# Four of each half's sixteen products of y on ScalarE instead of three, and delta made in one visit to its activation table

## The chip, the cores and the metric

The kernel runs on one core of one Trainium2 chip. The metric is the device time of one execution in microseconds (us), from the first instruction to the last. A core has five engines that run their own instruction streams in order and wait for each other through semaphores: TensorE (PE in the rows; PEld is its weight load), VectorE (DVE), ScalarE (ACT), GpSimd (POOL) and SyncE (SP), which here only issues DMAs.

## The reference

One layer of a network on x of shape (2, 512, 64, 64), that is two images of 4096 tokens with 512 channels. A Mamba block (the mixer) is followed by a mixture of six experts.

```python
xz = xn @ in_proj_w.T;  xin, z = split(xz)              # 1024 inner channels each
xc = silu(depthwise_conv(xin, 4 taps) + conv_b)
dt, Bm, Cm = split(xc @ x_proj_w.T)                     # 32, 16 and 16 columns
delta = softplus(dt @ dt_proj_w.T + dt_proj_b)
# for every token t, inner channel d, state n (16 of them):
h[d, n] = exp(delta[d] * A[d, n]) * h[d, n] + delta[d] * u[d] * B[n]
y[d]    = sum_n h[d, n] * C[n]   + u[d] * D_skip[d]
x = x + ((y * silu(z)) @ out_proj_w.T)
...
x = x + experts(layernorm(x))
```

## The kernel before, in words

All arithmetic is float32. The mixer runs over 32 chunks of 256 tokens. A chunk's scan is cut into 32 units: unit = 16 * half + n, where a half is four tiles of 128 inner channels (4 x 256 = 1024 elements in a row of each partition) and n is one of the 16 states. I write `k` for the chunk that is scanned, `k + 1` for the one that is prepared under it, and `k - 1` for the one that is finished under it. Each engine's program is written out by hand: for each unit the unit's own step, then what is listed for that unit of the next and the last chunks. So every engine runs its list strictly in that order, and the table of unit numbers in the code is the schedule.

The steps of a unit:

- `decay` (ScalarE): exp(delta * A) for the unit into `da` in PSUM, 4 instructions. There are two `da` buffers (`DS`), so it can start when the scan two units back has ended.
- `inject` (GpSimd): the product delta * u * B into `dbh`, a copy that keeps a state, and a copy of the carried-in column. There are four `dbh` buffers (`HS`): `inject` of a unit waits until TensorE has turned the unit four before it.
- `scan` (VectorE): h = da * h + dbh, in place in `dbh`.
- `turn_h` (TensorE): eight transposes of the unit's h into `h_tok` in PSUM, of which there is one. It waits until the product of the unit before has read `h_tok`.
- the product of y: h_tok times the column C[n], with tokens on partitions. Most are `add_y` on VectorE (two instructions of 128x512 that multiply and add into `y_t`), issued one unit late (`LAG`), behind the scan of the next unit. The states in `BEGIN` are `first_y` on ScalarE (two plain products, into a tile of their own): n = 0 into `y_t`, the others into `y_x`, one tile per state, shared by the two halves.

When a half's 16 products are there, `turn_back` on TensorE transposes the parts of y back and sums them in PSUM (it adds u * D_skip too), `gate` on VectorE multiplies with silu(z), and `out_tile` projects. Under the scan the next chunk is prepared: `in_tile` (TensorE), `take_xin` and `make_tap` (ScalarE: conv input and the products of the taps), `add_tap` (GpSimd: twelve sums of taps a chunk), `silu_u` and `silu_z` (ScalarE, with a table load ahead and one behind), `dt_pair` (TensorE: two of delta's eight tiles into one bank), `soft` (ScalarE: softplus of them into `delta`, again between two table loads), `make_du` (GpSimd: delta * u of a half), `first_decay` and `make_carry` (GpSimd: what is carried into the chunk). `centre1`, `scale1`, `centre2`, `scale2` are the layer norms on VectorE.

Everything that TensorE makes besides h goes through `ring`, two banks of PSUM that are filled in turn in the order of `RING`: a product can start only when the one two places before it in this list has been read. A turn listed ahead of `turn_h` can so hold up `turn_h`.

After the mixer, `build_experts` runs. It is not touched by the change.

Of the kernel before, what the change touches and what calls it, by code (L numbers as in the profile page):

```python
# [39 lines left out]
BEGIN = (0, 11, 14)  # L40
# [29 lines left out]
        (MEAN1, 2), (Z23, 1), (X_PROJ, 1), (MEAN2, -1), (DT0, 1), (DT1, 1), (TB0, 0), (TURN_C, 1), (TB1, 0),  # L70
        (Z45, 1), (VAR1, 2), (DT2, 1), (DT3, 1), (Z67, 1), (VAR2, -1))
RING_FIRST = ((0, MEAN1), (0, VAR1), (0, XIN0), (0, XIN1), (0, XIN2), (0, XIN3), (0, Z01), (1, MEAN1), (0, Z23),
              (0, X_PROJ), (0, DT0), (0, DT1), (0, TURN_C), (0, Z45), (1, VAR1), (0, DT2), (0, DT3), (0, Z67),
              (1, XIN0), (1, XIN1), (1, XIN2), (1, XIN3), (1, Z01), (2, MEAN1), (1, Z23), (1, X_PROJ), (1, DT0),
              (1, DT1), (0, TB0), (1, TURN_C), (0, TB1), (1, Z45), (2, VAR1), (1, DT2), (1, DT3), (1, Z67))
# [22 lines left out]
def build_mixer(nc, w_in, w1_in, w1_loaded, early, early_in, r_in, x, vecs, ident_in, mean_in, wi_in, wo_in, wx_in, wdt_in, tsum, b_scr, x2_scr, tn_scr):  # L98
    with ExitStack() as ctx:
# [180 lines left out]
        def _(pool):  # L280
# [103 lines left out]
            for unit in range(UNITS):  # L384
                inject(0, unit)
                if unit == 2:
                    make_du(0, 1)
                elif unit == 4:
                    make_carry(0, 1)
                elif unit == 8:  # L390
                    add_tap(1, 0, 0)
                    add_tap(1, 0, 1)
                elif unit == 10:
                    add_tap(1, 0, 2)
                elif unit == 13:
                    add_tap(1, 1, 0)
                elif unit == 14:
                    add_tap(1, 1, 1)
                elif unit == 15:
# [3 lines left out]
                elif unit == 17:  # L403
                    add_tap(1, 2, 1)
                elif unit == 18:
                    add_tap(1, 2, 2)
                elif unit == 19:
                    add_tap(1, 3, 0)
                elif unit == 20:
                    add_tap(1, 3, 1)  # L410
                    add_tap(1, 3, 2)
                elif unit == 24:
                    keep_tail(2)
                elif unit == 25:
                    first_decay(1, 0)
                elif unit == 29:
                    make_du(1, 0)
                    make_carry(1, 0)

            for k in range(1, CHUNKS + 2):  # L420
                scans, prepare, normalize, finish, late = runs(k)
                for unit in range(UNITS):
                    if scans:
                        inject(k, unit)
                    if unit == 1:
                        if scans and not first_of_image(k):
                            first_decay(k, 1)
                    elif unit == 2:
                        if scans:
                            make_du(k, 1)  # L430
                    elif unit == 4:
                        if scans:
                            make_carry(k, 1)
                    elif unit == 8:
                        if prepare:
                            add_tap(k + 1, 0, 0)
                            add_tap(k + 1, 0, 1)
                    elif unit == 10:
                        if prepare:
                            add_tap(k + 1, 0, 2)  # L440
                    elif unit == 12:
                        if late:
                            sum_tokens(k - 2)
                    elif unit == 13:
                        if prepare:
                            add_tap(k + 1, 1, 0)
                    elif unit == 14:
                        if prepare:
                            add_tap(k + 1, 1, 1)
# [1288 lines left out]
```

## Time and profile before

| | |
|---|---|
| median of three runs | 5119.6 us (5119.27 to 5131.42) |
| the profiled execution, its own time | 5127.43 us |
| its span, from the first instruction to the last | 5125.6 us |
| first scan of the mixer starts | 70.04 us |
| last product of y of the mixer starts | 3666.41 us |
| mean granted TensorE clock | 0.972 |
| busy: TensorE, VectorE, ScalarE, GpSimd | 93%, 76%, 70%, 66% of the span |

The mixer takes the first 3.67 ms, the experts most of the rest. The busy shares are those of the whole span; the 40 slices of the page show all four engines at eight or nine tenths in the mixer, and TensorE alone so in the experts. So the shares in this table do not tell which engine sets the mixer's pace; the waits do.

### The profile page before, as it was taken

The numbers are of one execution on the slowest core, as the hardware profiler recorded it, in microseconds if no ns is written. First come the engines' busy times: TensorE is split into PE (matmuls) and PEld (weight loads), VectorE is DVE, ScalarE is ACT, GpSimd is POOL, SyncE is SP. The second block draws the span as 40 slices with busy tenths as digits, with TensorE's granted clock in tenths as the row PEclk, the third lists the DMA queues.
The fourth block names the chain that finished last, engine by engine and source line by source line (L and its number), as shares of the span: only waits on it lengthen the run. The fifth ranks groups of instructions, "written<-read, shape, count | busy, mean of one in ns | idle before, by whom it ended". The sixth has DMA issues, their size and how long they took to land. (4 is left out here: it accounts for less than half of the span.)

```text
span 5125.6 us, 73809 instructions
## 1 busy us (share of the span) xinstructions
PE 4743.5 (93%) x25011; PEld 3928.1 (77%) x25011; DVE 3896.7 (76%) x3682; ACT 3578.0 (70%) x7283; POOL 3394.4 (66%) x3845
## 2 busy tenths in 40 slices
PE   7899999999999999999999999998699999999999
PEld 5777777777777777777777777777588888888887
DVE  4999999999999999999999999999732222222221
ACT  7888888988888898888889888988422222222222
POOL 6999999999999999999999999999410000000000
PEclk8999999999999999999999999999799999999999
DMA  2111111111112111111211111111220101010110
GB/s 95 50 55 56 62 60 55 56 57 56 54 59 65 54 54 59 55 56 58 62 55 56 54 59 55 56 63 50 85 74 25 50 25 50 25 50 25 40 35 17
DMA packets 139310, 272.50 MB, mean 53 GB/s; under 512 B 12561, under 2 KB 46225, under 8 KB 138546
## 3 DMA queue, kind: packets, MB, share of 16 engines
q1 hardware_dynamic: 138936, 267.77, 16.3%
q8 instruction: 203, 3.33, 0.3%
q14 instruction: 171, 1.40, 0.1%
HBM read 216.86 MB, written 50.86 MB: 52 GB/s over the span
## 5 line engine op out<-in xcount | busy, mean ns | idle before, releaser
L361 POOL TENSOR_TENSOR dbh<-du,b_rep 128x1020 f32<-128x1020 f32 x1024 | 2415.2, 2359 | 63.0 <-PE h_tok L548 54.2
L1238 DVE TENSOR_TENSOR_SCAN dbh<-da,dbh 128x1024 f32<-128x1024 f32 x1024 | 2319.3, 2277 | 15.2 <-POOL dbh L364 7.8
L967 ACT ACTIVATE da<-delta,neg_a 128x255 f32<-128x255 f32 x4096 | 1702.8, 468 | 264.3 <-DVE dbh L1238 261.1
L548 PE MATMUL h_tok<-ident,dbh 128*128 128x128 f32 x8192 | 1170.7, 283 | 298.3 <-DVE y_t L1249 275.1
L548 PEld LDWEIGHTS h_tok<-ident,dbh 128*128 128x128 f32 x8192 | 941.9, 144 | 570.6 <-DVE dbh L1238 401.0
L1249 DVE SCALAR_TENSOR_TENSOR y_t<-h_tok,c_tok,y_t 128x512 f32<-128x512 f32 x1664 | 1151.7, 733 | 31.2 <-PE h_tok L548 31.1
L511 PE MATMUL ring<-xn,w_big 128*128 128x256 f32 x4096 | 1031.6, 396 | 8.1 <-ACT xn L869 4.4
L1598 DVE SCALAR_TENSOR_TENSOR g_lo<-g,wf,g_hi 128x512 fp32r<-128x512 f32 x256 | 194.3, 759 | 1068.4 <-ACT g_hi L1559 1068.4
L1555 ACT ACTIVATE g<-h_ps,early 128x512 f32<-128x512 f32 x256 | 176.3, 688 | 1014.4 <-PE h_ps L1503 1014.4
L511 PEld LDWEIGHTS ring<-xn,w_big 128*128 128x128 f32 x4096 | 785.0, 200 | 125.1 <-ACT delta L951 16.0
L325 POOL TENSOR_TENSOR cv<-cv,taps 128x512 f32<-128x512 f32 x384 | 491.3, 1280 | 51.1 <-ACT taps L897 38.9
L580 PE MATMUL ring<-zs,w_out 128*128 128x256 f32 x2048 | 494.6, 380 | 0.0
L580 PEld LDWEIGHTS ring<-zs,w_out 128*128 128x128 f32 x2048 | 375.2, 190 | 43.5
L1516 PE MATMUL acc<-g_hi,w_hi 128*128 128x512 f32 x1024 | 398.5, 389 | 0.5 <-DVE g_lo L1598 0.5
L1516 PE MATMUL acc<-g_lo,w_hi 128*128 128x512 f32 x1024 | 398.4, 389 | 0.0
L1516 PE MATMUL acc<-g_hi,w_lo 128*128 128x512 f32 x1024 | 398.4, 389 | 0.0
L897 ACT ACTIVATE taps<-xin,vec 128x256 f32<-128x256 f32 x768 | 340.8, 506 | 0.1
L1503 PE MATMUL h_ps<-t_hi,w_hi 128*128 128x512 f32 x1024 | 274.8, 390 | 0.9 <-DVE t_lo L1593 0.9
L1503 PE MATMUL h_ps<-t_hi,w_lo 128*128 128x512 f32 x1024 | 274.5, 390 | 0.0
L1503 PE MATMUL h_ps<-t_lo,w_hi 128*128 128x512 f32 x1024 | 273.7, 389 | 0.0
L1503 PEld LDWEIGHTS h_ps<-t_hi,w_hi 128*128 128x128 f32 x1024 | 192.6, 188 | 41.2 <-issue 1.3
L1516 PEld LDWEIGHTS acc<-g_hi,w_hi 128*128 128x128 f32 x1024 | 192.1, 188 | 40.9 <-DVE g_lo L1598 0.9
(124 smaller groups left out, 5177.4 us busy)
## 6 DMA issues: line engine op xcount, KB each, us to landing
b_rep<-b_scr SPq DMA_DIRECT2D x512, 256.0 KB, 3.2
x_t<-in_x SPq DMA_DIRECT2D x32, 512.0 KB, 4.6
x<-in_x SPq DMA_DIRECT2D x32, 512.0 KB, 4.6
x_scr<-x SPq DMA_DIRECT2D x32, 512.0 KB, 4.2
tn_scr<-d SPq DMA_DIRECT2D x32, 512.0 KB, 4.3
tn<-tn_scr SPq DMA_DIRECT2D x32, 512.0 KB, 6.7
x2t<-x_scr SPq DMA_DIRECT2D x32, 512.0 KB, 5.4
out<-x2t SPq DMA_DIRECT2D x16, 1024.0 KB, 5.1
```

The costliest lines, as they stand in the source:

```text
L325: pool.tensor_tensor(cv[:, d, :], cv[:, d, :], taps[:, j], ALU.add).then_inc(conv_step, 1)
L361: pool.tensor_tensor(slot[:, :, 1:T], du[:, half, :, 1:T], rep, ALU.mult)
L511: mm = pe.matmul(dst[:, tile * T:tile * T + T], w_in[:, kt, m * P:m * P + P], xn[:, kt, :], start=kt == 0, stop=kt == KT - 1)
L548: mm = pe.transpose(h_tok[:, ts, d * P:d * P + P], dbh[:, unit % HS, d, ts * P:ts * P + P], ident[:, :])
L580: mm = pe.matmul(dst[:, (m % 2) * T:(m % 2) * T + T], w_out[:, d, m * P:m * P + P], zs[:, c % 2, d, :], start=False, stop=d == DT - 1)
L897: last = act.activation(taps[:, j, tile, :], xin[:, d, j:j + T], ACT.Copy, scale=vec[:, V_CW + d * TAPS + j:V_CW + d * TAPS + j + 1])
L967: last = act.activation(da[:, unit % DS, d, 1:T], delta[:, k % 2, HT * half + d, 1:T], ACT.Exp, scale=neg_a[:, HT * half + d, n:n + 1])
L1238: dve.tensor_tensor_scan(h, da[:, unit % DS].rearrange("p a t -> p (a t)"), h, 0.0, ALU.mult, ALU.add).then_inc(h_ready, 1)
L1249: dve.scalar_tensor_tensor(acc, h_tok[:, ts, :], c_tok[:, k % 2, ts, n:n + 1], acc, ALU.mult, ALU.add).then_inc(y_added, 1)
L1503: mm = pe.matmul(h_ps[:, f % 4, :], w[:, kt, cols], t[:, parity, kt, :], start=i == 0, stop=i == len(terms) - 1)
L1516: mm = pe.matmul(acc[:, m, :], w[:, f, cols], t[:, f % 2, :], start=f == 0 and i == 0, stop=f == FT - 1 and i == 2)
L1598: dve.scalar_tensor_tensor(g_lo[:, f % 2, :], g[:, f % 2, :], wf[:, f, image:image + 1], g_hi[:, f % 2, :], ALU.mult, ALU.subtract).then_i ...
```

## The change

`BEGIN` gets a fourth state: n = 0, 10, 12, 14 in place of n = 0, 11, 14, in both halves. So two `add_y` in a chunk (one in each half) become `first_y`, `y_x` grows from two tiles to three, and each of the four `turn_back` in a chunk has four parts to transpose in place of three. `soft` makes all of delta in one visit at unit 25, where there were two visits at units 25 and 31; this needs all four `dt_pair` at unit 23, and `RING` changes with it. Many steps of the schedule move by a unit or some: on GpSimd `make_du` of the first half goes from unit 29 to 25, its second half from 2 to 4, `make_carry` of the second half from 4 to 10, both `first_decay` to the end of the chunk before, and the tap sums from units 8 to 20 to units 9 to 20 with four of them at unit 20.

```diff
-BEGIN = (0, 11, 14)
+BEGIN = (0, 10, 12, 14)
...
 RING = ((TB2, -1), (XIN0, 1), (TB3, -1), (XIN1, 1), (OUT01, -1), (XIN2, 1), (XIN3, 1), (OUT23, -1), (Z01, 1),
-        (MEAN1, 2), (Z23, 1), (X_PROJ, 1), (MEAN2, -1), (DT0, 1), (DT1, 1), (TB0, 0), (TURN_C, 1), (TB1, 0),
-        (Z45, 1), (VAR1, 2), (DT2, 1), (DT3, 1), (Z67, 1), (VAR2, -1))
+        (MEAN1, 2), (Z23, 1), (X_PROJ, 1), (MEAN2, -1), (DT0, 1), (DT1, 1), (DT2, 1), (DT3, 1), (TB0, 0),
+        (TURN_C, 1), (TB1, 0), (Z45, 1), (VAR1, 2), (Z67, 1), (VAR2, -1))
...
-            def soft(c, half):
+            def soft(c):
 
                 act.preload_act_table_set("softplus")
                 ge(act, da_ready, (c - 1) * UNITS)
                 ge(act, du_ready, (c - 1) * 2)
-                for q in (2 * half, 2 * half + 1):
+                for q in range(4):
```

In the list of VectorE only `scale1` moves, from unit 29 to 31. In ScalarE's list the products go to the units 12, 14, 16 (states 10, 12, 14 of the first half), 28, 30 and unit 0 of the next chunk (the second half's), `silu_z` goes from unit 8 to 4, `square1` from 23 to 30, `square2` from 26 to 29, and the taps and the takes move by a unit or two.

GpSimd, units 8 to 11 of a chunk in the middle of the mixer. In each unit the row of L361 is the product of `inject`, L346 and L364 are its two copies, L325 is one tap sum, and L305, L314 and L317 are the three steps of `make_carry`. Before:

```order
L361 TENSOR_TENSOR dbh<-du,b_rep 128x4x255
L346 COPY state<-dbh 128x4
L364 COPY dbh<-carry 128x4
L325 TENSOR_TENSOR cv<-cv,taps 128x512 x2
L361 TENSOR_TENSOR dbh<-du,b_rep 128x4x255
L346 COPY state<-dbh 128x4
L364 COPY dbh<-carry 128x4
L361 TENSOR_TENSOR dbh<-du,b_rep 128x4x255
L346 COPY state<-dbh 128x4
L364 COPY dbh<-carry 128x4
L325 TENSOR_TENSOR cv<-cv,taps 128x512
L361 TENSOR_TENSOR dbh<-du,b_rep 128x4x255
```

Now, from unit 9 on:

```order
L361 TENSOR_TENSOR dbh<-du,b_rep 128x4x255
L346 COPY state<-dbh 128x4
L364 COPY dbh<-carry 128x4
L325 TENSOR_TENSOR cv<-cv,taps 128x512
L361 TENSOR_TENSOR dbh<-du,b_rep 128x4x255
L346 COPY state<-dbh 128x4
L364 COPY dbh<-carry 128x4
L305 TENSOR_TENSOR carry<-du,b_first 128x64
L314 TENSOR_TENSOR passed<-first_da,state 128x64
L317 TENSOR_TENSOR carry<-carry,passed 128x64
L325 TENSOR_TENSOR cv<-cv,taps 128x512
L361 TENSOR_TENSOR dbh<-du,b_rep 128x4x255
```

Before, two of the twelve tap sums stood ahead of unit 10's `inject`, and now one does; `make_carry` stood at unit 4 and now stands behind unit 10's `inject`. So more of GpSimd's list lies between unit 10 and unit 21 than before.

ScalarE, units 23 to 25, ahead of and at the visit to the softplus table. L967 (now L980) is `decay`, L915 (L928) `take_z`, L853 (L866) `square1`, L931 (L944) `take_xd`, L951 (L964) the softplus of one bank, L939 and L940 (L952, L953) `take_c`. Before:

```order
L915 ACTIVATE zs<-ring 128x512
L853 ACTIVATE cv<-x_t 128x1024
L967 ACTIVATE da<-delta,neg_a 128x255 x4
L931 ACTIVATE xd<-ring,vec 96x256
L967 ACTIVATE da<-delta,neg_a 128x255 x4
L945 ACT_TABLE_LOAD
L951 ACTIVATE delta<-ring 128x512 x2
L953 ACT_TABLE_LOAD
L939 ACTIVATE b_first<-ring 128x16
L940 ACTIVATE c_tok<-ring 128x32
L967 ACTIVATE da<-delta,neg_a 128x255 x4
```

Now:

```order
L928 ACTIVATE zs<-ring 128x512
L980 ACTIVATE da<-delta,neg_a 128x255 x4
L944 ACTIVATE xd<-ring,vec 96x256
L980 ACTIVATE da<-delta,neg_a 128x255 x8
L958 ACT_TABLE_LOAD
L964 ACTIVATE delta<-ring 128x512 x4
L966 ACT_TABLE_LOAD
L980 ACTIVATE da<-delta,neg_a 128x255 x4
L952 ACTIVATE b_first<-ring 128x16
L953 ACTIVATE c_tok<-ring 128x32
```

Four softplus stand between the loads, and `take_c` has gone behind the next `decay`; the second visit, of unit 31, is gone.

VectorE, from unit 27 (before) and 26 (now) into unit 0 of the next chunk (L1238, now L1258, is `scan`, L1249/L1269 `add_y`, L1259/L1279 `gate`, L1230/L1250 `scale1`). Before:

```order
L1238 SCALAR_TENSOR_TENSOR dbh<-da,dbh 128x1024
L1249 SCALAR_TENSOR_TENSOR y_t<-h_tok,c_tok,y_t 128x512 x2
L1259 TENSOR_TENSOR zs<-zs,ring 128x512
L1238 SCALAR_TENSOR_TENSOR dbh<-da,dbh 128x1024 x2
L1249 SCALAR_TENSOR_TENSOR y_t<-h_tok,c_tok,y_t 128x512 x2
L1230 TENSOR_TENSOR x_t<-x_t,ring 128x1024
L1238 SCALAR_TENSOR_TENSOR dbh<-da,dbh 128x1024
L1249 SCALAR_TENSOR_TENSOR y_t<-h_tok,c_tok,y_t 128x512 x2
L1238 SCALAR_TENSOR_TENSOR dbh<-da,dbh 128x1024 x2
L1249 SCALAR_TENSOR_TENSOR y_t<-h_tok,c_tok,y_t 128x512 x2
```

Now:

```order
L1258 SCALAR_TENSOR_TENSOR dbh<-da,dbh 128x1024
L1269 SCALAR_TENSOR_TENSOR y_t<-h_tok,c_tok,y_t 128x512 x2
L1258 SCALAR_TENSOR_TENSOR dbh<-da,dbh 128x1024
L1279 TENSOR_TENSOR zs<-zs,ring 128x512
L1258 SCALAR_TENSOR_TENSOR dbh<-da,dbh 128x1024
L1269 SCALAR_TENSOR_TENSOR y_t<-h_tok,c_tok,y_t 128x512 x2
L1258 SCALAR_TENSOR_TENSOR dbh<-da,dbh 128x1024 x2
L1269 SCALAR_TENSOR_TENSOR y_t<-h_tok,c_tok,y_t 128x512 x2
L1258 SCALAR_TENSOR_TENSOR dbh<-da,dbh 128x1024
L1250 TENSOR_TENSOR x_t<-x_t,ring 128x1024
L1258 SCALAR_TENSOR_TENSOR dbh<-da,dbh 128x1024
L1269 SCALAR_TENSOR_TENSOR y_t<-h_tok,c_tok,y_t 128x512 x2
```

The first row is unit 27's scan before, and unit 26's now; the `gate` stands behind unit 27's scan in both. Before, the two products of unit 26 stood between that scan and the `gate`; now they are gone, and the products of unit 28 in place of those of unit 27. So one pair fewer stands from here to the end of the chunk, and `scale1` stands behind the chunk's last scan.

## Rows read from the trace of the kernel before

**Rows 1.** VectorE's waits, 450 to 3560 us: total, times, longest.
```profile
DVE y_t L1249 <- PE h_tok L548: 26.2, 20, 2.0
DVE dbh L1238 <- POOL dbh L364: 6.7, 28, 1.3
```

**Rows 2.** The page's groups: busy us, mean ns, idle before them.
```profile
L361 POOL TENSOR_TENSOR dbh<-du,b_rep 128x1020 f32<-128x1020 f32 x1024 | 2415.2, 2359 | 63.0 <-PE h_tok L548 54.2
...
L967 ACT ACTIVATE da<-delta,neg_a 128x255 f32<-128x255 f32 x4096 | 1702.8, 468 | 264.3 <-DVE dbh L1238 261.1
L548 PE MATMUL h_tok<-ident,dbh 128*128 128x128 f32 x8192 | 1170.7, 283 | 298.3 <-DVE y_t L1249 275.1
...
L1249 DVE SCALAR_TENSOR_TENSOR y_t<-h_tok,c_tok,y_t 128x512 f32<-128x512 f32 x1664 | 1151.7, 733 | 31.2 <-PE h_tok L548 31.1
```

**Rows 3.** VectorE in order of time, one chunk: start, duration, group, [idle before].
```profile
1988.00 2.29 DVE L1238 TENSOR_TENSOR_SCAN dbh<-da,dbh 128x1024 f32<-128x1024 f32 x1
...
2003.19 2.28 DVE L1238 TENSOR_TENSOR_SCAN dbh<-da,dbh 128x1024 f32<-128x1024 f32 x1
2005.39 1.38 DVE L1249 SCALAR_TENSOR_TENSOR y_t<-h_tok,c_tok,y_t 128x512 f32<-128x512 f32 x2
2006.69 2.28 DVE L1238 TENSOR_TENSOR_SCAN dbh<-da,dbh 128x1024 f32<-128x1024 f32 x1
...
2053.13 2.29 DVE L1238 TENSOR_TENSOR_SCAN dbh<-da,dbh 128x1024 f32<-128x1024 f32 x1 [0.21 <-POOL dbh L364]
...
2056.64 2.28 DVE L1238 TENSOR_TENSOR_SCAN dbh<-da,dbh 128x1024 f32<-128x1024 f32 x1
...
2072.35 2.28 DVE L1238 TENSOR_TENSOR_SCAN dbh<-da,dbh 128x1024 f32<-128x1024 f32 x1
...
2096.34 1.41 DVE L1249 SCALAR_TENSOR_TENSOR y_t<-h_tok,c_tok,y_t 128x512 f32<-128x512 f32 x2 [1.43 <-PE h_tok L548]
...
2101.20 2.28 DVE L1238 TENSOR_TENSOR_SCAN dbh<-da,dbh 128x1024 f32<-128x1024 f32 x1
```

**Rows 4.** GpSimd in order of time, the same chunk.
```profile
2009.28 2.36 POOL L361 TENSOR_TENSOR dbh<-du,b_rep 128x1020 f32<-128x1020 f32 x1
...
2024.92 1.28 POOL L325 TENSOR_TENSOR cv<-cv,taps 128x512 f32<-128x512 f32 x1
...
2053.03 2.35 POOL L361 TENSOR_TENSOR dbh<-du,b_rep 128x1020 f32<-128x1020 f32 x1
...
2067.15 0.42 POOL L296 TENSOR_TENSOR first_da<-neg_a,delta 128x64 f32<-128x64 f32 x1 [3.54 <-ACT delta L951]
...
2077.98 2.38 POOL L288 TENSOR_TENSOR du<-delta,u 128x1024 f32<-128x1024 f32 x1
2080.49 0.33 POOL L305 TENSOR_TENSOR carry<-du,b_first 128x64 f32<-128x64 f32 x1
```

**Rows 5.** TensorE in order of time: the turn of unit 22.
```profile
2059.71 1.22 PE L548 MATMUL h_tok<-ident,dbh 128*128 128x128 f32 x8 [0.55 <-DVE y_t L1249]
```

**Rows 6.** ScalarE in order of time, unit 25 and its visit to the table.
```profile
2062.45 1.67 ACT L967 ACTIVATE da<-delta,neg_a 128x255 f32<-128x255 f32 x4 [1.44 <-DVE dbh L1238]
2064.14 1.28 ACT L945 ACT_TABLE_LOAD   x1
...
2069.32 1.67 ACT L967 ACTIVATE da<-delta,neg_a 128x255 f32<-128x255 f32 x4
```

**Rows 7.** TensorE in two stretches: length, busy (instructions), clock, DMA.
```profile
2080.00:2085.00 5.00, 4.67 (x26) 1.00 0.05 19
2085.00:2090.00 5.00, 4.33 (x15) 0.69 0.14 52
```

**Rows 8.** ScalarE's groups, columns as in rows 2.
```profile
L984 ACT ACTIVATE y_x<-h_tok,c_tok 128x512 f32<-128x512 f32 x256 | 161.6, 679 | 21.6 <-PE h_tok L548 20.4 <-issue 0.2
```

**Rows 9.** TensorE in order of time, within a `turn_back`.
```profile
2000.20 0.27 PE L565 MATMUL ring<-ident,y_t 128*128 128x128 f32 x1
...
2000.53 0.27 PE L565 MATMUL ring<-ident,y_t 128*128 128x128 f32 x1
```

More of the change, by code:

```diff
@@ L414, in _ @@
                 elif unit == 25:
+                    make_du(1, 0)
                     first_decay(1, 0)
-                elif unit == 29:
-                    make_du(1, 0)
+                elif unit == 30:
                     make_carry(1, 0)
+                elif unit == 31:
+                    first_decay(1, 1)
             for k in range(1, CHUNKS + 2):
@@ L424, in _ @@
                         inject(k, unit)
[L425 to L428, printed above, removed]
+                    if unit == 4:
                         if scans:
                             make_du(k, 1)
-                    elif unit == 4:
+                    elif unit == 5:
+                        if late:
+                            sum_tokens(k - 2)
+                    elif unit == 9:
+                        if prepare:
+                            add_tap(k + 1, 0, 0)
+                    elif unit == 10:
                         if scans:
                             make_carry(k, 1)
-                    elif unit == 8:
                         if prepare:
-                            add_tap(k + 1, 0, 0)
                             add_tap(k + 1, 0, 1)
-                    elif unit == 10:
+                    elif unit == 11:
                         if prepare:
@@ L472, in _ @@
                     elif unit == 25:
+                        if prepare:
+                            make_du(k + 1, 0)
                         if prepare and not first_of_image(k + 1):
                             first_decay(k + 1, 0)
-                    elif unit == 29:
+                    elif unit == 30:
                         if prepare:
-                            make_du(k + 1, 0)
                             make_carry(k + 1, 0)
+                    elif unit == 31:
+                        if prepare and not first_of_image(k + 1):
+                            first_decay(k + 1, 1)
         @block.tensor
@@ L619, in _ @@
             dt_pair(0, 1)
+            dt_pair(0, 2)
+            dt_pair(0, 3)
             turn_c(0)
@@ L679, in _ @@
                     dt_pair(1, 1)
+                    dt_pair(1, 2)
+                    dt_pair(1, 3)
+                elif unit == 24:
                     turn_back(0, 0)
+                elif unit == 25:
                     turn_c(1)
-                elif unit == 25:
                     turn_back(0, 1)
@@ L1118, in _ @@
                     elif unit == 4:
-                        if scans and not first_of_image(k):
-                            first_exps(k, 1)
+                        if scans:
+                            silu_z(k)
                     elif unit == 5:
@@ L1178, in _ @@
                         if prepare:
+                            take_z(k + 1, 0)
                             silu_u(k + 1)
[L1180 removed]
+                    elif unit == 22:
                         if prepare:
                             take_z(k + 1, 1)
[L1183 to L1185 removed]
+                    elif unit == 23:
                         if prepare:
```

305 lines of the change are left out of this document (155 added, 150 removed).

## The prediction

> **What bounds the kernel now.** I read the page's groups first, then VectorE's waits, and then one chunk in order of time on each engine. The chunk has to be read engine by engine, since all four are busy in the mixer and only waits tell them apart. From the first scan at 70.04 us to the last product at 3666.41 us the mixer takes (3666.41 - 70.04) / 32 = 112.4 us a chunk. VectorE is nearly never idle in it: between 450 and 3560 us, 27.7 chunks, it waits 26.2 us for turns of h and 6.7 us for GpSimd [rows 1], 1.2 us a chunk. The others idle more. ScalarE waits 261 us in all for scans, TensorE 275 us for products of y (8.2 and 8.6 us a chunk), and GpSimd's waits ahead of its products come to 2 us a chunk [rows 2]. So VectorE sets the pace, with no more than 1.2 us a chunk left to others.
>
> Those 1.2 us are the warning. The longer ones (20 of 27.7 chunks, at the end of a chunk) are for a turn. The short ones, 28 in 27.7 chunks, are for GpSimd: once in every chunk, at unit 21, where 0.21 us stand in this one [rows 1, 3]. A wait of 0.2 us in every chunk means that GpSimd arrives there just with VectorE. From unit 5 to unit 25 of this chunk it stands still nowhere; then it waits 3.54 us for delta [rows 4]. So there are two stretches to cost: up to unit 21, where GpSimd is level with VectorE, and from unit 26 on, where it has air.
>
> **The products taken from VectorE.** 4 instructions a chunk, 2 pairs. A pair moves the next scan by 2006.69 - 2005.39 = 1.30 us [rows 3] (733 ns each by the group, less the overlap). 32 chunks x 2 x 1.30 = 83.2 us if nothing else binds. One pair goes from the stretch from unit 2 to unit 21, the other from unit 26 on.
>
> **First half: nothing gained.** `inject` of unit 10 can't start before unit 6 is turned. A turn that has nothing ahead of it ends 4.29 us after its scan's start (unit 22: 2059.71 + 1.22 - 2056.64) [rows 3, 5], so for unit 6, whose scan starts at 2003.19, at 2007.5. Before, this `inject` started at 2009.28, and all GpSimd has to do until unit 22's `inject` at 2053.03 took 43.75 us without a gap [rows 4]. Now one more tap sum (1.23 net of its overlap, from 1.28) and `make_carry` (three steps of about 0.33) stand in this stretch: 46.0 us. 2007.5 + 46.0 = 2053.5, against 2053.13 when scan 21 started before. Without GpSimd, VectorE would be there 0.21 + 1.30 us earlier, at 2051.6. So VectorE will wait about 1.9 us at unit 21 in each chunk, in place of 0.2, and the first pair is worth nothing. Bounds: +1.5 us a chunk if GpSimd has less to do than I count, -0.4 us if all is as computed. I take 0.
>
> GpSimd does get to unit 10 in time. From its release at 2067.15 it has 16 units at 2.63, two `make_du` (2.38), two `first_decay` (0.4), one `make_carry` and a sum of taps, 50 us in all, and lands before the turn of the next unit 6 by more than a microsecond, so it is this turn that holds it, and an earlier start would not help.
>
> **Units 25 and 26: -0.2 us.** `make_du` (2.38) now goes with `first_decay` (0.42) right behind the wait for delta: 2067.15 + 2.38 + 0.37 + 2.63 = 2072.53 before unit 26's `dbh` is there, and scan 26 started at 2072.35 [rows 3, 4]. ScalarE is as close. It started the visit at 2064.14 and the next `decay` at 2069.32 [rows 6]. Two more softplus come in; TensorE must fill each bank after the one before it is read, so I count 1 us each, 2.0 us. About 1.1 us of `take_c` and its wait go behind the `decay`. So it starts at 2070.2, ends at 2071.9, and is hidden by 0.4 us. I take 0.2 us a chunk, bounds 0 to 1.
>
> Here a rule of the Trainium skill speaks against the change. The row has 5.18 us from the first load to the next `decay`, with two loads of 1.28 us in it [rows 6]. ScalarE: Activation LUTs, section "What ACT_TABLE_LOAD costs", counts about 1.38 us of drain on top of each switch; with two such drains unit 26's `decay` would end at about 2074.7, VectorE would wait 2.3 us a chunk there, and nearly all of the gain would go. The trace disagrees: 5.18 us hold both loads, two softplus, and waits, with no room for two drains.
>
> **ScalarE as a whole.** It gets 4 products of 679 ns [rows 8], 2.4 us net of overlap, and loses two loads of 1.28: even. It has 8 us of waits a chunk [rows 2]. The three products of states 10, 12 and 14 come where VectorE goes fastest (two scans in a row three times), so ScalarE has no air around unit 19, but GpSimd is later still at unit 21, and what is lost before it is covered by that wait.
>
> **TensorE.** 16 more transposes a chunk. Three take 2000.53 - 2000.20 = 0.33 us [rows 9], so 1.8 us; it has 8.6 us of waits. On the path they lie at `turn_back` of the first half only (0.44 us), ahead of the first `gate`, inside the 0.2 us above.
>
> **End of the chunk: +1.3 and half of a stall.** From scan 26 at 2072.35 to scan 2 of the next chunk at 2101.20 lie 28.85 us with the wait of 1.43 us for the turn of unit 31 in it [rows 3]. One pair goes (-1.30), and GpSimd has air: after unit 26 it makes a unit in 2.63 us, VectorE takes 3.50 or 2.20. The wait of 1.43 is the other thing. TensorE's clock falls there: 1.00 up to 2085, 0.69 from 2085 to 2090 [rows 7], a mix of 2.4 and 1.2 GHz, behind turns that waited. TensorE: Matmul & The Clock Gate (Trainium skill, section "The HAM clock gate") says that an idle TensorE is halved, and the trace agrees with it. The new order takes the two `dt_pair` from there and gives the turns of units 26, 28 and 30 to ScalarE, but `token_mean`, the last `in_tile` and the wait for `square1` go there. TensorE will again have short pieces between waits. I can't tell if the clock falls, and as a chunk gets shorter it will fall in some chunks and not in others: I take half of the 26.2 / 27.7 = 0.95 us, +0.5 us a chunk, bounds -1 to +0.95.
>
> **Ahead of the first scan** one of two visits goes, two loads of 1.28: +2.6 us once. The end of the mixer and the experts are as before.
>
> **Sum.** 0 - 0.2 + 1.3 + 0.5 = 1.6 us a chunk, less 0.1 for the first half's small loss: 1.5 x 32 = 48, with 2.6 ahead 51 us. From the profiled execution's 5127.4 that is 5076. The median of the three runs is 7.8 us below that execution, so I expect 5069 (1.0% less).
>
> **The rivals.**
> - *GpSimd isn't late at unit 21* (0.12). Both pairs count, the short waits go, and the stall at the end goes at least in part: 83 + 16 + 3 = 102 us, 5018. For it: GpSimd has 2 us of waits ahead of its products and 3.54 us for delta in a chunk [rows 2, 4], so over a whole chunk it is not full. Against it: the limit by the turn of unit 6 and 46 us of work behind it.
> - *The stall at the end grows* (0.17). TensorE falls to 1.2 GHz in every chunk, and `in_tile`, which now waits there for `take_z` with the turn of unit 30 behind it, makes the turn of unit 31 about 1 us later still: 1.5 - 0.5 - 1.0 = 0, so within some 15 us of 5117.
> - *Slower* (0.08). The four `dt_pair` now stand ahead of unit 24's turn, and the third and fourth wait until ScalarE has read the first two. If this takes 2 us more than I count (the clock falls there too), the turn of unit 24, the first `turn_back` and the `gate` are late, and `decay` 26 as well: 2 us x 32 = 64 against 51 gained, 5133. It turns the sign from 1.6 us on. The rule on drains above would end here too, by way of `decay` 26; since the visit in the trace has no room for them, it holds 0.02 of these 0.08.
> - *The first pair counts by half* (0.15): 0.65 x 32 = 21 more, 5048.
> - My forecast (0.48), its own range 5050 to 5090.
> - ScalarE: Activation LUTs, section "Rules for kernel authors", would leave multiplications on VectorE. By the rows one product costs 679 ns on ScalarE and 733 on VectorE [rows 2, 8], so it is even here, and the rule changes nothing but the warning on ScalarE's air.
>
> **Range and chances.** 5025 to 5103 leaves out half of the first rival and most of the slower cases. A measurement of this kernel can tell about 0.3%, 15 us, from no change: faster than 5104 0.81, within 0.11, slower 0.08.
>
> **What the profile after would show.** A wait of VectorE's scan for `dbh` of GpSimd, about 32 times, over 1 us each, in front of unit 21's scan, 45 to 60 us in all. `y_t` products 1536 instead of 1664. VectorE's wait for turns 10 to 25 us. GpSimd's wait for delta at `make_du` about 3 us. First scan at about 67.5 us. The prediction is wrong if VectorE's waits stay near 46 us in all (then 5018), or if its waits for ScalarE's `da` or for `zs` come up to some microseconds a chunk.

## The result, and the profile after

The changed kernel takes 5143.15 us (median of five runs, 5140.57 to 5145.99) against 5119.6 for the kernel before: ratio 1.0044, 95% interval 1.0034 to 1.0055. It is slower by 0.4%, where I forecast 1.0% faster (5069). The profiled execution has a span of 5144.2 us, 18.6 more than before. All ratios below are to the kernel before on the same chip. Its median was 5127.5 us on the chip of e1 to e4, 5119.5 on that of e5 to e8 and 5121.4 on that of e9 to e11. In all traces 1458 to 1460 us pass from the last product of y to the end, so the chips run alike; what differs is the mixer of the kernel before, which is slower in executions with a lower mean clock (0.970 to 0.973). So two changed kernels from different chips are compared below by their own times, and differences of a few us between them are not read.

VectorE's waits in the mixer (450 to 3560 us: total, times, longest), which answer to [rows 1]:

```profile
DVE zs L1279 <- PE ring L563: 52.8, 24, 3.4
DVE dbh L1258 <- POOL dbh L364: 43.7, 28, 2.6
DVE y_t L1269 <- PE h_tok L546: 19.5, 28, 0.7
```

There is a new first line: `gate` waits for `turn_back`, 52.8 us. GpSimd's line grew from 6.7 us to 43.7, and the line for turns fell from 26.2 to 19.5 us with its longest wait from 2.0 to 0.7. The groups that answer to [rows 2] (busy us, mean ns, idle before them):

```profile
L361 POOL TENSOR_TENSOR dbh<-du,b_rep 128x1020 f32<-128x1020 f32 x1024 | 2413.7, 2357 | 131.9 <-PE h_tok L546 126.6
...
L980 ACT ACTIVATE da<-delta,neg_a 128x255 f32<-128x255 f32 x4096 | 1705.6, 469 | 200.4 <-DVE dbh L1258 195.1
L546 PE MATMUL h_tok<-ident,dbh 128*128 128x128 f32 x8192 | 1179.7, 283 | 254.2 <-DVE y_t L1269 217.0
...
L1269 DVE SCALAR_TENSOR_TENSOR y_t<-h_tok,c_tok,y_t 128x512 f32<-128x512 f32 x1536 | 1062.4, 732 | 27.6 <-PE h_tok L546 27.2
```

VectorE has 128 products of y fewer and 89 us less of them. GpSimd's waits ahead of `inject` have doubled, nearly all for turns: it is not full over a chunk, but it stands still at one place of the chunk and is late at another.

To see where the time went I measured, in order of time, from one fixed instruction of VectorE to the next, in 28 chunks of each trace, and took the mean (us a chunk; `gate` is the first of the chunk, the 1.13 us that `centre1` takes are in its column, `scale2` is in the chunk after):

| | scan 6 to `centre1` | `centre1` to scan 21 | scan 21 to `gate` | `gate` to scan 26 | scan 26 to `scale2` | `scale2` to scan 6 | sum |
|---|---|---|---|---|---|---|---|
| before | 48.52 | 1.42 | 18.74 | 0.59 | 26.65 | 16.53 | 112.46 |
| after | 48.01 | 2.72 | 20.66 | 0.63 | 24.47 | 16.54 | 113.03 |
| difference | -0.51 | +1.30 | +1.92 | +0.04 | -2.18 | 0 | +0.57 |

0.57 x 32 = 18.2 us, nearly all of the spans' difference of 18.6. The end of the chunk gave 2.18 us. The first half lost 0.79 (-0.51 + 1.30), and 1.92 us were lost in a place where I had put 0.2: ahead of the first `gate`. The mean granted clock of the whole execution is 0.978, against 0.972 before: TensorE spends less time at the lower clock than before (106 against 164 us between 450 and 3560 us), and yet the kernel is slower, since it falls at a place that VectorE waits for.

One chunk there, VectorE, from scan 24 to scan 26 (start, duration, [idle before]):

```profile
1848.25 2.28 DVE L1258 TENSOR_TENSOR_SCAN dbh<-da,dbh 128x1024 f32<-128x1024 f32 x1
...
1851.76 2.28 DVE L1258 TENSOR_TENSOR_SCAN dbh<-da,dbh 128x1024 f32<-128x1024 f32 x1
1853.95 1.38 DVE L1269 SCALAR_TENSOR_TENSOR y_t<-h_tok,c_tok,y_t 128x512 f32<-128x512 f32 x2
1858.71 0.69 DVE L1279 TENSOR_TENSOR zs<-zs,ring 128x512 f32<-128x512 f32 x1 [3.37 <-PE ring L563]
1859.31 2.28 DVE L1258 TENSOR_TENSOR_SCAN dbh<-da,dbh 128x1024 f32<-128x1024 f32 x1
```

The `gate` starts 3.37 us late. TensorE in the same time: all four `dt_pair` (L536), the turn of unit 24, and the beginning of the first `turn_back` (L555 and L563):

```profile
1847.85 4.43 PE L536 MATMUL ring<-xd,w_dt 33*128 33x256 f32 x16
1852.21 1.97 PE L546 MATMUL h_tok<-ident,dbh 128*128 128x128 f32 x8
1853.97 1.91 PE L555 MATMUL ring<-u,diag_d 128*128 128x256 f32 x4
1855.68 0.42 PE L563 MATMUL ring<-ident,y_t 128*128 128x128 f32 x1
```

And the granted clock in four stretches of it (length, busy, clock, DMA):

```profile
1846.00:1850.00 4.00, 3.46 (x18) 1.00 0.22 69
1850.00:1854.00 4.00, 4.00 (x17) 0.63 0.00 1
1854.00:1858.00 4.00, 4.00 (x17) 0.51 0.00 0
1858.00:1862.00 4.00, 4.00 (x36) 1.00 0.26 66
```

In the stretch from 1850 the clock falls, and from 1854 to 1858 it is 0.51: TensorE is at 1.2 GHz, the lower of its two levels. Up to there it had been busy for 3.46 of 4.00 us and then without a gap. Its two diagonal products take 1.71 us until the transposes start (1853.97 to 1855.68). In the next chunk the clock is 1.00 all the way, and the same instructions are

```profile
1961.60 3.89 PE L536 MATMUL ring<-xd,w_dt 33*128 33x256 f32 x16
1965.42 1.10 PE L546 MATMUL h_tok<-ident,dbh 128*128 128x128 f32 x8
1966.35 1.03 PE L555 MATMUL ring<-u,diag_d 128*128 128x256 f32 x4
1967.22 0.27 PE L563 MATMUL ring<-ident,y_t 128*128 128x128 f32 x1
```

with 0.87 us in place of 1.71. There the `gate` starts 0.16 us late (18.79 us behind scan 21, against 18.63 where nothing holds it). So in one trace both cases stand side by side: with the clock up, what now stands ahead of the first `turn_back` (four `dt_pair` in place of two, and the turn of unit 24) costs VectorE about the 0.2 us that I had put. But then TensorE has no air left there, and all that it loses by the clock, 1.8 or 3.4 us, goes to the `gate`. Of the 28 chunks 4 had the clock up at this place in full, and 8 lost the larger amount.

The first half went by the mechanism that I had worked out. GpSimd, from unit 9's `inject` on, and VectorE's scans 6 and 21:

```profile
2011.97 2.35 POOL L361 TENSOR_TENSOR dbh<-du,b_rep 128x1020 f32<-128x1020 f32 x1 [1.85 <-PE h_tok L546]
...
2014.52 1.28 POOL L325 TENSOR_TENSOR cv<-cv,taps 128x512 f32<-128x512 f32 x1
2015.75 2.35 POOL L361 TENSOR_TENSOR dbh<-du,b_rep 128x1020 f32<-128x1020 f32 x1
...
2018.31 0.34 POOL L305 TENSOR_TENSOR carry<-du,b_first 128x64 f32<-128x64 f32 x1
...
2053.75 5.53 POOL L325 TENSOR_TENSOR cv<-cv,taps 128x512 f32<-128x512 f32 x4
2059.25 2.36 POOL L361 TENSOR_TENSOR dbh<-du,b_rep 128x1020 f32<-128x1020 f32 x1
```

```profile
2011.22 2.28 DVE L1258 TENSOR_TENSOR_SCAN dbh<-da,dbh 128x1024 f32<-128x1024 f32 x1
...
2061.97 2.29 DVE L1258 TENSOR_TENSOR_SCAN dbh<-da,dbh 128x1024 f32<-128x1024 f32 x1 [1.53 <-POOL dbh L364]
```

GpSimd stands still 1.85 us for the turn of unit 5 (I had it held by the turn of unit 6, one `inject` later), and from there it waits for no other engine until scan 21 has waited for it 1.53 us. Unit 10 starts 2015.75 - 2011.22 = 4.53 us behind scan 6 (I had 4.29), and from there to unit 22's `inject` it takes 46.1 us (I had 46.0).

### The profile page after: what moved, and what is told of

It is laid out like the page before. It is cut to its first block and busy times, and to the rows that moved or that the text cites. A ratio compares the mean times of both kernels' runs of the same rounds, so it can differ in the third digit from the quotient of the medians.

```text
span 5144.2 us, 74674 instructions
## 1 busy us (share of the span) xinstructions
PE 4773.1 (93%) x25523; PEld 3952.1 (77%) x25523; DVE 3815.1 (74%) x3554; ACT 3575.7 (70%) x7347; POOL 3389.8 (66%) x3845
## 3 DMA queue, kind: packets, MB, share of 16 engines
q1 hardware_dynamic: 138936, 267.77, 16.1%
## 5 line engine op out<-in xcount | busy, mean ns | idle before, releaser
L361 POOL TENSOR_TENSOR dbh<-du,b_rep 128x1020 f32<-128x1020 f32 x1024 | 2413.7, 2357 | 131.9 <-PE h_tok L546 126.6
L1258 DVE TENSOR_TENSOR_SCAN dbh<-da,dbh 128x1024 f32<-128x1024 f32 x1024 | 2316.7, 2275 | 49.2 <-POOL dbh L364 48.0
L980 ACT ACTIVATE da<-delta,neg_a 128x255 f32<-128x255 f32 x4096 | 1705.6, 469 | 200.4 <-DVE dbh L1258 195.1
L546 PEld LDWEIGHTS h_tok<-ident,dbh 128*128 128x128 f32 x8192 | 930.3, 143 | 560.6 <-DVE dbh L1258 355.5
L1269 DVE SCALAR_TENSOR_TENSOR y_t<-h_tok,c_tok,y_t 128x512 f32<-128x512 f32 x1536 | 1062.4, 732 | 27.6 <-PE h_tok L546 27.2
L509 PEld LDWEIGHTS ring<-xn,w_big 128*128 128x128 f32 x4096 | 740.7, 192 | 177.9 <-issue 69.5
L325 POOL TENSOR_TENSOR cv<-cv,taps 128x512 f32<-128x512 f32 x384 | 490.2, 1277 | 43.2 <-ACT taps L910 28.4
L578 PE MATMUL ring<-zs,w_out 128*128 128x256 f32 x2048 | 508.7, 379 | 0.0
L997 ACT ACTIVATE y_x<-h_tok,c_tok 128x512 f32<-128x512 f32 x384 | 239.9, 676 | 3.0 <-PE h_tok L546 2.7
L563 PE MATMUL ring<-ident,y_x 128*128 128x128 f32 x1536 | 239.6, 279 | 0.0
```

The lines of the kernel that those rows point to most:

```text
L325: pool.tensor_tensor(cv[:, d, :], cv[:, d, :], taps[:, j], ALU.add).then_inc(conv_step, 1)
L361: pool.tensor_tensor(slot[:, :, 1:T], du[:, half, :, 1:T], rep, ALU.mult)
L509: mm = pe.matmul(dst[:, tile * T:tile * T + T], w_in[:, kt, m * P:m * P + P], xn[:, kt, :], start=kt == 0, stop=kt == KT - 1)
L546: mm = pe.transpose(h_tok[:, ts, d * P:d * P + P], dbh[:, unit % HS, d, ts * P:ts * P + P], ident[:, :])
L578: mm = pe.matmul(dst[:, (m % 2) * T:(m % 2) * T + T], w_out[:, d, m * P:m * P + P], zs[:, c % 2, d, :], start=False, stop=d == DT - 1)
L980: last = act.activation(da[:, unit % DS, d, 1:T], delta[:, k % 2, HT * half + d, 1:T], ACT.Exp, scale=neg_a[:, HT * half + d, n:n + 1])
```

## Experiments

My theory after the result was A: TensorE's clock falls at the four `dt_pair`, whose products use 33 of its 128 rows and wait in between for ScalarE to read the banks; the first `turn_back` behind them is late. The rivals: the fourth product overloads an engine; or the waits alone do it, by making TensorE late or by bringing its clock down, whatever the rows.

| | ratio to before | interval | median, us |
|---|---|---|---|
| the change | 1.0044 | 1.0034 to 1.0055 | 5143.2 |
| e1_gate_after_scan | 1.0011 | 1.0002 to 1.0020 | 5132.5 |
| e2_dt_96_rows | 0.9912 | 0.9899 to 0.9926 | 5082.9 |
| e3_one_visit_only | 1.0112 | 1.0099 to 1.0126 | 5184.2 |
| e4_four_products_only | 1.0011 | 1.0002 to 1.0020 | 5133.2 |
| e5_before_96_rows | 0.9952 | 0.9939 to 0.9964 | 5094.4 |
| e6_96_rows_pool_early | 0.9884 | 0.9869 to 0.9900 | 5059.3 |
| e7_dt_64_rows | 0.9943 | 0.9931 to 0.9956 | 5091.4 |
| e8_one_visit_96_rows | 0.9996 | 0.9987 to 1.0005 | 5117.4 |
| e9_products_96_rows | 0.9968 | 0.9957 to 0.9980 | 5105.2 |
| e10_pool_early_33_rows | 0.9970 | 0.9957 to 0.9982 | 5105.4 |
| e11_three_products_96_rows | 1.0023 | 1.0013 to 1.0034 | 5134.1 |

**The first `gate` behind the scan of unit 26**

```diff
                         scan(k, unit)
+                        if unit == 26:
+                            gate(k, 0)
                         if unit >= LAG and (unit - LAG) % STATES not in BEGIN:
...
-                    elif unit == 25:
-                        if scans:
-                            gate(k, 0)
```

> The changed kernel with the first gate of a chunk issued behind the scan of unit 26 instead of ahead of it; nothing else moves. Theory A: VectorE's wait for the first turn_back (66 us in all, 31 times) is a delay of TensorE that ends 1.7 or 3.4 us after VectorE asks for it; behind the scan VectorE asks 2.2 us later, so about 50 us of it go, and the time falls from 5143 to about 5095. Theory B: the delay of TensorE is carried on (the second turn_back waits for the first gate, the turn of unit 26 stands behind it), so the wait comes back at the second gate or at a product of y, and the time stays at 5135 to 5150.

5132.5: only 11 us less, near theory B's end. VectorE's waits of the whole run:

```profile
DVE dbh L1258 <- POOL dbh L364: 68.7, 58, 2.7
DVE y_t L1269 <- PE h_tok L546: 29.9, 47, 2.6
...
DVE zs L1279 <- PE ring L563: 16.1, 14, 2.1
```

The wait for `turn_back` fell from 66.1 to 16.1 us, as A has it, but 20 us came up as 27 more waits for GpSimd (unit 26's `dbh`), and the stretch from scan 26 on has the moved `gate` in it. Without the `gate` (0.6 us) ahead of it, scan 26 waits 0.77 us for GpSimd in a chunk (20.1 us, 26 times); so behind the `gate` it would wait 0.1 to 0.2 us: my 0.2 us at this place was there, under the larger wait. More came back behind it, at the second `gate` (12.4 us in 11 chunks) and at products of y. So the time is theory B's, but only the second part of this is B's mechanism; the first is GpSimd. Where VectorE asks does not matter much, and the run does not tell why TensorE is late.

**The rows of the products for delta.** The weight table is padded with rows of zeros, and the operand is all of `xd` in place of its first 33 rows.

```diff
-        w_dt = sb("w_dt", [RANK + 1, INNER])
+        w_dt = sb("w_dt", [XR, INNER])
...
-                                   xd[0:RANK + 1, c % 2, :], start=True, stop=True)
+                                   xd[:, c % 2, :], start=True, stop=True)
```

> The changed kernel with the products of dt made over 96 rows instead of 33 (the weight table is padded with zeros, so the values stay the same). Theory A1: TensorE's clock falls at these products because few of its rows work; over 96 rows it stays at 1.00 in most chunks, VectorE's wait for the first turn_back falls from 66 to under 15 us, time about 5095. Theory A2: the clock falls because TensorE stands still between the four pairs, each waiting for the bank that ScalarE reads; then the rows make no difference: 66 us, 5143.

5082.9, 60 us (1.2%) faster than the change, with the same instructions in the same order. VectorE's waits, 450 to 3560 us, and TensorE at the four pairs and the turn behind them:

```profile
DVE dbh L1258 <- POOL dbh L364: 44.0, 28, 2.6
DVE y_t L1269 <- PE h_tok L546: 19.6, 28, 0.7
DVE zs L1279 <- PE ring L563: 1.9, 1, 1.9
```

```profile
2036.93 3.81 PE L536 MATMUL ring<-xd,w_dt 96*128 96x256 f32 x16
2040.58 1.15 PE L546 MATMUL h_tok<-ident,dbh 128*128 128x128 f32 x8
```

52.8 us of waiting for `turn_back` have become 1.9, and the other two lines are as after the change. Between 450 and 3560 us the clock does not fall at this place in any of the 28 chunks. The four pairs still take 3.65 us until the turn (2036.93 to 2040.58). At the full clock the 16 products start 0.216 us apart, 3.45 us in all, so 0.20 us of this is pauses; over 33 rows with the clock up it was 3.82 us, with 0.37 us of pauses. So this run took away a little of the pauses too, and by itself does not quite tell A1 from A2. The next one does.

The same with 64 rows:

```diff
-        w_dt = sb("w_dt", [RANK + 1, INNER])
+        w_dt = sb("w_dt", [64, INNER])
...
-                                   xd[0:RANK + 1, c % 2, :], start=True, stop=True)
+                                   xd[0:64, c % 2, :], start=True, stop=True)
```

> The changed kernel with the products of dt over 64 rows. If the share of TensorE's rows that work counts towards its clock, 64 rows lie between: clock at half in fewer chunks than with 33, time between 5083 and 5143, say 5100. If 33 rows differ from 96 by something else (a cost of the partition count in itself), 64 gives one of the two ends.

5091.4: between, and nearer to 96. TensorE at the same place in one chunk:

```profile
2045.76 3.89 PE L536 MATMUL ring<-xd,w_dt 64*128 64x256 f32 x16
2049.58 1.10 PE L546 MATMUL h_tok<-ident,dbh 128*128 128x128 f32 x8
```

That is 3.82 us until the turn, with the same distances between the starts of all 16 products, and so the same pauses, as over 33 rows with the clock up. And yet the clock falls here in none of the same 28 chunks, where over 33 rows it fell in 24. So it is the rows and not the waits: A1, and A2 is out. The `gate` is 18.79 us behind scan 21 in each of them, 0.16 us more than over 96 rows, as much as the pauses are longer; 0.16 x 32 = 5 of the 8.5 us between the two runs. I had expected a time in between because the clock would fall in fewer chunks; the time is in between, but not for that. The mean granted clock is 0.978 with 33 rows, 0.989 with 64 and 0.990 with 96: no difference between 64 and 96 is shown.

**The two parts alone, over 33 rows.** First the visit alone: the four `dt_pair` at unit 23, one `soft` at unit 25, the new `RING`; then the products alone on the schedule of before.

```diff
 BEGIN = (0, 11, 14)
...
                             dt_pair(k + 1, 1)
+                            dt_pair(k + 1, 2)
+                            dt_pair(k + 1, 3)
```

> The kernel before with only one part of the change: all four products for delta at unit 23, one softplus visit at unit 25, the ring order that goes with it; BEGIN stays (0, 11, 14), and nothing else moves. Theory A: the visit is what costs. VectorE waits about 2 us a chunk for the first turn_back (clock at half), the wait of 0.95 us at the chunk's end goes, about +1 us a chunk: 5120 + 32 = about 5150. Theory B: the visit costs nothing by itself, the loss comes from the rest of the rearrangement: 5095 to 5120.

5184.2, 1.1% slower: the visit alone costs more than the whole change. VectorE waits for turns, since `turn_back` stands at unit 23 there, ahead of the turn of unit 24 (whole run):

```profile
DVE y_t L1242 <- PE h_tok L548: 94.3, 34, 8.0
```

```diff
-BEGIN = (0, 11, 14)
+BEGIN = (0, 10, 12, 14)
```

The second edit also puts the `first_y` at the units 12, 14, 16, 28, 30 and 0 of ScalarE's list; `RING`, the visits and GpSimd's list stay.

> The kernel before with only the other part: BEGIN (0, 10, 12, 14), with the products put at units 12, 14, 16, 18, 28, 30 and 0 of ScalarE's list, two visits for delta as before, all of GpSimd's list as before. By the prediction's working: the pair of the first half is worth nothing because of GpSimd at unit 21 (its wait grows from 0.25 to about 1.5 us a chunk), the second one is worth 1.3 us a chunk: 42 us, 5078. If both pairs count: 5037. If ScalarE or TensorE has no air for the fourth product: 5110 or more.

5133.2, where the prediction's working gave 5078. The first half's pair was worth nothing, as expected: from scan 6 to scan 21 it takes 49.92 us a chunk, 49.94 before. But GpSimd's wait there grew to 0.55 us a chunk and not to 1.5; waits for ScalarE's exponentials at units 14 and 18 (0.49 and 0.15 us a chunk) took the rest. The second half did not give its 1.3 us: from scan 26 to `scale2` it takes 26.72 us, 26.65 before. VectorE's waits, 450 to 3560 us:

```profile
DVE y_t L1256 <- PE h_tok L548: 34.8, 34, 1.1
DVE x_t L1237 <- ACT ring L862: 23.7, 27, 1.1
DVE dbh L1245 <- POOL dbh L364: 15.5, 28, 1.6
DVE dbh L1245 <- ACT da L967: 14.9, 36, 0.5
```

`scale1` at unit 29 (the line with x_t) now waits for ScalarE nearly every chunk, and ScalarE's exponentials are late 36 times. So the pair gives nothing at the chunk's end unless `scale1`, `square1` and the second visit are out of its way. The change's 2.18 us there are two parts: 0.9 us for the stall, which the visit alone takes away too (25.78 us in e3), and 1.3 us for the pair.

**The same over 96 rows.** The kernel before, then each part alone, all with the edit of e2:

```diff
-        w_dt = sb("w_dt", [RANK + 1, INNER])
+        w_dt = sb("w_dt", [XR, INNER])
...
-                                   xd[0:RANK + 1, c % 2, :], start=True, stop=True)
+                                   xd[:, c % 2, :], start=True, stop=True)
```

> The kernel before with the products of dt over 96 rows instead of 33, nothing else. Theory A1 (rows decide the clock): the fall of the clock at the end of the chunk in the kernel before also comes from the two pairs over 33 rows there; its wait of 1.7 us in about half of the chunks goes, 0.9 us a chunk, 30 us: about 5095. If the stall there comes from the short pieces between waits, whatever the rows: 5120 to 5128.

5094.4, as expected. The kernel before loses 25 us (0.5%) to the same cause: from scan 26 to `scale2` all 28 chunks take 25.78 us, where before half of them took 27.5 (the waits below are of the whole run).

```profile
DVE dbh L1238 <- POOL dbh L364: 6.6, 28, 1.3
...
DVE y_t L1249 <- PE h_tok L548: 3.2, 3, 1.5
```

The clock still falls 24 times between 450 and 3560 us here, over 96 rows, but elsewhere in the chunk (units 26, 2 and 3), where VectorE's waits for TensorE come to 1 us in all. So the rows decide at the place of these products, and are not the only thing that brings the clock down.

> The kernel before with one softplus visit only, now over 96 rows. With 33 rows it took 5184, VectorE waiting 94 us in all for turns. Theory A1: most of this wait is TensorE at half clock and goes: 5184 - 70 = 5114. If it is TensorE standing still for the banks: 5170 to 5184.

5117.4, 67 us less than over 33 rows; the waits for turns (94.3 us) have become

```profile
DVE y_t L1242 <- PE h_tok L548: 26.4, 34, 4.5
```

> The kernel before with four products (BEGIN (0, 10, 12, 14)), two visits for delta, now over 96 rows. It completes the square of visit and products over 96 rows (before 5094, visit alone 5117, both with the new schedule 5083). With 33 rows it took 5133, VectorE waiting 24 us for scale1 and 47 us for turns, at the chunk's end. If this is TensorE at half clock, as in the kernel before: 5133 - 30 = about 5100, or less. If the fourth product itself makes the end of the chunk late: 5125 to 5133.

5105.2: 28 us less than over 33 rows, the first of the two answers. Here the clock does still fall at unit 30, in 14 of 28 chunks (27 over 33 rows), and VectorE waits 14.2 us for the turns behind it; the wait of `scale1` for ScalarE is as over 33 rows, 23.7 us. What else brings the clock down in this schedule stays open.

Together (medians in us; "all" is the change, which has the rearranged lists besides the two parts):

| | before | visit alone | products alone | all |
|---|---|---|---|---|
| over 33 rows | 5119.6 | 5184.2 | 5133.2 | 5143.2 |
| over 96 rows | 5094.4 | 5117.4 | 5105.2 | 5082.9 |
| difference | -25 | -67 | -28 | -60 |

With the padding on both sides, the change is 11.5 us (0.2%) faster than the kernel before (5082.9 against 5094.4; the spans of the two traces differ by 15.7 us), and without it it is 0.4% slower. The ratios of the table above would give 0.4% for the first, because the kernel before took 8 us longer on the chip of e2 than on that of e5. Neither part alone gains anything over 96 rows; only both with the new schedule do. Which of its moves that takes beside `scale1` was not run.

**The first half.** On GpSimd the first tap sums go back by a unit, and the carry goes to unit 7 (its exponential on ScalarE from unit 7 to 3).

```diff
-                    elif unit == 9:
+                    elif unit == 7:
+                        if scans:
+                            make_carry(k, 1)
+                    elif unit == 8:
                         if prepare:
                             add_tap(k + 1, 0, 0)
-                    elif unit == 10:
-                        if scans:
-                            make_carry(k, 1)
+                    elif unit == 9:
                         if prepare:
                             add_tap(k + 1, 0, 1)
```

> The changed kernel with 96 rows, and on GpSimd the first two tap sums back at units 8 and 9 and the carry of the second half at unit 7 (its exponential on ScalarE goes from unit 7 to 3). Theory: GpSimd stands still for a turn ahead of unit 9 and is then 46 us late for unit 21; 2.2 us of its list go into the time it stands still, VectorE's wait at unit 21 (1.4 us a chunk) goes: 5083 - 45 = 5038. Rival: another engine is just as late there (ScalarE's exponentials, or the turns), and the time stays above 5065.

5059.3, 24 us less than without it, about half of what I expected; 1.2% faster than the kernel before, and the fastest of all. The traces bear out the 24 us (spans 5056.2 and 5079.0, and 0.74 us a chunk less from scan 6 to scan 21, times 32). VectorE's waits in the whole run:

```profile
DVE dbh L1259 <- POOL dbh L364: 26.3, 32, 1.9
DVE y_t L1270 <- PE h_tok L548: 24.2, 33, 1.4
...
DVE zs L1280 <- PE ring L565: 6.1, 5, 2.1
```

The wait for `dbh` fell from 49.4 us to 26.3 (0.77 us at unit 21 in a chunk in place of 1.5). GpSimd now stands still for turns at units 11 and 13 (0.50 and 0.63 us in one chunk), so a part of the 2.2 us is given back there.

The same edit of GpSimd's list on the changed kernel, with its 33 rows:

> The changed kernel with only the earlier tap sums and carry on GpSimd, over 33 rows as it was changed. The two repairs lie in different stretches of a chunk (unit 21 and unit 25), so they should add: 5143 - 24 = 5119. If the clock's wait at unit 25 takes up what unit 21 gives (TensorE late by the clock, not by VectorE): 5135 to 5143.

5105.4: better than expected (the change less 38 us, where 24 were), and 0.3% faster than the kernel before without touching the rows. The two lines, whole run, are

```profile
DVE zs L1280 <- PE ring L565: 48.6, 26, 3.4
...
DVE dbh L1259 <- POOL dbh L364: 26.4, 31, 1.9
```

The wait for `turn_back` is 48.6 us in place of 66.1: of 28 chunks the clock fell ahead of the first `gate` in 20, where it did in 24. Why, I can't say.

**The worth of the fourth product**, in the new schedule over 96 rows. The `first_y` of state 10 is left out of ScalarE's list too.

```diff
-BEGIN = (0, 10, 12, 14)
+BEGIN = (0, 12, 14)
```

> The changed kernel over 96 rows with BEGIN (0, 12, 14): state 10 of each half goes back to VectorE, and ScalarE and TensorE lose its work. By the prediction's first term the pair of the first half is worth nothing, since GpSimd is late at unit 21 anyway (the wait there falls from 1.4 to about 0.2 us), and the second half's is worth 1.3 us a chunk: 5083 + 42 = 5125. If both pairs count: 5083 + 83 = 5166.

5134.1, against 5082.9 with it, 9 us above the first answer: the two pairs are worth 51 us, for 83 us of VectorE's work. GpSimd's line, whole run, 49.4 us with four products:

```profile
DVE dbh L1248 <- POOL dbh L364: 19.5, 32, 1.7
```

By stretches: from scan 26 to `scale2` 25.79 us against 24.47 (+1.32, the whole pair); from scan 6 to scan 21 51.10 against 50.74 (49.33 + 1.77, 48.01 + 2.73). The first half's pair of 1.30 us is worth 0.36. (The clock fell in this trace at units 28 and 29 in most chunks, its mean is 0.979 over 96 rows; VectorE does not wait there.)

## Why the prediction was wrong

- **VectorE sets the pace, GpSimd is level with it at unit 21**: right.
- **First half, 0 in the terms and -0.1 in the sum (bounds -0.4 to +1.5)**: the mechanism was right, the size off, and outside the bounds. Measured -0.79 us a chunk. The working itself gave -0.4 (2053.5 against 2053.13), and I took less. The rest is that GpSimd started unit 10 at 4.53 us behind scan 6 where I had 4.29, held at unit 9, and small differences. VectorE also waits 0.7 us for the turn of unit 17, which is hidden by the later wait. In the new schedule the pair's own worth is 0.36 (e11); what costs is the work moved behind unit 10's `inject`, since e6 wins 0.74 us by moving some of it back.
- **Units 25 and 26, -0.2 us (bounds 0 to 1)**: this is the step that failed. It was -1.96 (1.92 of it ahead of the `gate`). Of TensorE's work ahead of the first `gate` I counted only the new transposes, at full clock ("0.44 us, ahead of the first `gate`, inside the 0.2 us"), and nothing for the third and fourth `dt_pair`. With the clock up that comes out by luck: it uses up all of TensorE's air there and costs 0.16 us. That is so in 4 chunks of 28. I had read the fall of the clock at the end of the chunk [rows 7] as a matter of short pieces between waits and looked for it only there. I also wrote that the trace agrees with the rule on an idle TensorE; rows 7 show it busy for 4.67 and 4.33 of 5 us, and do not bear that out. It came from the products over 33 rows (e5 takes it away with the rows alone), and the change moved all four of them in a row ahead of the turn and `turn_back` that VectorE waits for next. Three things carry this: the chunks with and without the fall in one trace, e2 (rows alone, 60 us), and e7 (rows alone with the pauses unchanged, no fall at this place).
- **The end of the chunk, +1.3 and half of a stall**: +2.18. The stall (0.9) went entirely, with the `dt_pair` at which it stood. But it took more than the pair: with two visits left in place the products alone gave nothing there (e4).
- **Ahead of the first scan, +2.6 us**: +1.2 in this pair of traces (70.04 to 68.83). In the other six traces with the change's start the first scan stands at 66.3 to 67.7, and in three others with that of before (e4, e5, e9) at 69.7 to 70.1, so 2.6 was about right.
- **The signs in the profile after**: GpSimd's wait at unit 21 (28 times, 43.7 us; 48.0 in the whole run), the 1536 products and the wait for turns (19.5 us) came as written. What decided was the sign of being wrong: a wait for `zs` of some us a chunk (1.9).
- **The rival Slower (0.08)** names the place and the mechanism that came (third and fourth `dt_pair` ahead of unit 24's turn, the clock fallen, `gate` late) at 2 us a chunk. The sum then gave 5133; it was 5143. Over 32 chunks the first half's -0.8 in place of -0.1 is 22 us more, and the end of the chunk and this place together gave about 20 less; the rest lies within the 8 us by which executions of the kernel before differ. I gave it 0.08 because I had no row of what TensorE does with these products at full clock and at half; the row that would have told is the mean of 428 ns for a product of 33 rows and 256 columns against 396 for one of 128 rows, both with weights of 128 columns: the smaller one is slower. With the clock up both take 0.38 us apiece, so the mean said that these products met the lower clock more often.
- **The drains of the Trainium skill** (ScalarE: Activation LUTs, "What ACT_TABLE_LOAD costs"): not seen. The Trainium skill counts about 1.38 us of drain on top of each switch. After the change unit 26's `decay` starts 1628.48 - 1622.12 = 6.36 us behind the first load in one chunk. Two loads and four softplus are 4.96 of it, and four pauses ahead of the softplus (0.18, 0.18, 0.44 and 0.58) are 1.38, an equal number by chance: they stand where ScalarE waits for a bank from TensorE, and the `decay` starts 0.01 us behind the end of the second load.

## What to carry to other kernels

When an edit moves TensorE's work, look at what the granted clock does behind that very work, not only at its duration. Here 16 products over 33 rows brought it down for what came next, and the same over 64 or 96 did not; it matters who waits for that. The mean clock of the execution does not tell: it rose while the kernel got slower. Padding the operands with zero rows costs nothing here (one instruction takes 0.376 us over 33 rows and 0.379 over 96 with the clock up). It is worth a try wherever few rows are at work ahead of something that is waited for, and the clock must be read again after it, since it fell over 96 rows too at other places. And a part taken off the pacing engine is worth only what the next engine in line leaves at that place of the schedule: read the second engine's stretch without gaps, and what holds its start, before crediting it.

## What the runs showed of the hardware

The granted clock depended on the number of TensorE's rows at work: the same 16 instructions with the same starts and pauses ahead of the first `turn_back` went before a fall in 24 of 28 chunks (450 to 3560 us) over 33 rows and in none over 64; over 96 rows, with pauses shorter by 0.17 us, in none either. At other places it fell over 96 rows too: 24 times in e5, and at unit 30 in 14 of 28 chunks of e9. The mean duration of these products in the whole run is 386 ns over 96 rows, 397 over 64 and 415 over 33; over 33 rows 49 of the 512 products took more than 0.55 us, at the lower clock, over 64 rows 16, all in the first chunk, and over 96 none. The Trainium skill (TensorE: Matmul & The Clock Gate, section "The HAM clock gate") says that the clock follows how busy TensorE has been. No run here contradicts that, but the busy share in the rows does not tell the cases apart (3.46 and then 4.00 of 4.00 us around a fall, and the same instructions at the same times without one over 64 rows); these runs add that rows count. Four `tensor_tensor` of GpSimd in a row (128x512) took 1.37 us apiece (5.50 from the first to what follows), and one that stood alone between others 1.23.
